# Last attention layer of a fused eight-layer kernel: which engine adds the exponentials, when VectorE folds them, and when GpSimd copies keys, queries and values

**Profiler page.** How to read it: one execution, slowest core, us unless ns; L and a number is a source line. 1 busy time by engine, 2 the same in 40 slices (tenths; PEclk the granted TensorE clock), 3 DMA queues, 4 the chain that set the end, 5 groups by cost and what they waited for, 6 DMA issues and landing times.

```text
span 1860.0 us, 30812 instructions
## 1 busy us (share of the span) xinstructions
PE 1677.5 (90%) x11456; PEld 987.6 (53%) x11456; DVE 1409.4 (76%) x2377; ACT 1024.4 (55%) x1502; POOL 692.9 (37%) x319
## 2 busy tenths in 40 slices
PE   5999999989999999589898899998879899999997
PEld 2666666656666658245454455454446344544453
DVE  3666676446565541699999999999964699898986
ACT  3555666556666663255555565565544655555542
POOL 2000023024323400277677677766621133333321
PEclk9999999999999999799999999999979999999999
DMA  4010016002221110202012021120110000000000
GB/s 110 34 51 35 34 37 155 21 34 68 78 72 52 63 39 1 68 8 73 15 59 71 2 73 38 35 73 1 56 53 31 1 34 33 34 34 26 30 12 5
DMA packets 24143, 81.46 MB, mean 44 GB/s; under 512 B 3717, under 2 KB 10934, under 8 KB 24000
## 3 DMA queue, kind: packets, MB, share of 16 engines
q1 hardware_dynamic: 20976, 71.94, 11.5%
q0 software_dynamic: 3024, 7.60, 1.6%
HBM read 60.86 MB, written 18.66 MB: 43 GB/s over the span
## 4 chain that ended last, share of the span: by engine, by line
PE 49%; DVE 25%; issue 16%; ACT 5%; POOL 4%; SPq 0%; DVEq 0%; DMA 0%; POOLq 0%; ACTq 0%
PE TR L898 9%; PE PS L882 7%; PE PS L1014 6%; DVE m L2263 5%; PE PO L916 4%; DVE VV L2267 4%; DVE ACC L2267 3%; PE PM L1050 3%; PE PO L1050 3%; PE PS L846 3%; DVE ACC L2113 2%; PE TR L1442 2%; DVE ST L1977 2%; POOL ST L721 2%; PE PS L841 2%
## 5 line engine op out<-in xcount | busy, mean ns | idle before, releaser
L721 POOL TENSOR_SCALAR ST<-ST,limit 128x1500 f32<-128x1500 f32 x54 | 219.7, 4068 | 179.0 <-DVE limit L2329 179.0
L898 PEld LDWEIGHTS TR<-ident,ST 112*125 112x125 f32 x1536 | 192.3, 190 | 61.5 <-issue 59.6
L898 PE MATMUL TR<-ident,ST 112*125 112x112 f32 x1536 | 221.5, 280 | 0.7 <-ACT ST L1585 0.7
L1585 ACT ACTIVATE ST<-TR 125x448 f32<-125x448 f32 x256 | 139.0, 544 | 151.1 <-PE TR L898 151.1
L810 PE MATMUL TR<-ones,ident 128*128 128x448 f32 x434 | 186.8, 564 | 28.1 <-DVE VV L2299 13.4
L2263 DVE MAX8 m<-VV 128x8 f32<-128x750 f32 x224 | 203.2, 929 | 0.0
L1576 ACT ACTIVATE ST<-ST,least_r 112x1500 f32<-112x1500 f32 x128 | 196.8, 1538 | 5.4 <-DVE least_r L1977 5.3
L593 POOL TENSOR_TENSOR QP<-ACC,hm 128x672 f32<-128x672 f32 x15 | 19.6, 1307 | 457.6 <-PE PS L882 346.2
L725 POOL TENSOR_TENSOR ST<-ST 128x1500 f32<-128x1500 f32 x54 | 181.9, 3368 | 15.1 <-POOL ST L721 15.1
L1664 ACT ACTIVATE ST<-PS 125x448 f32<-125x448 f32 (+1 forms) x208 | 112.5, 543 | 130.2 <-PE PS L1014 126.1
L1014 PE MATMUL PS<-QP,KTT 128*125 128x448 f32 (+1 forms) x416 | 171.8, 549 | 4.4 <-ACT ST L1664 3.6
(11 more groups left out here) (346 smaller groups left out, 3142.8 us busy)
## 6 DMA issues: line engine op xcount, KB each, us to landing
NAT<-in_ctx SPq DMA_DIRECT2D x20, 750.0 KB
CT<-ctx_transposed SPq DMA_DIRECT2D x12, 750.0 KB, 10.8
ctx_transposed<-CT SPq DMA_DIRECT2D x8, 750.0 KB, 4.1
ctx_normal<-NAT SPq DMA_DIRECT2D x8, 750.0 KB
NAT<-ctx_normal SPq DMA_DIRECT2D x8, 750.0 KB
ctx_transposed<-QB SPq DMA_DIRECT2D x8, 750.0 KB, 10.9
KTT<-ctx_transposed SPq DMA_DIRECT2D x8, 750.0 KB, 4.3
VV<-ctx_normal SPq DMA_DIRECT2D x8, 750.0 KB
```

What stands on the lines that cost most here:

```text
L721: pool.tensor_scalar(P[:, k % 2, :], SC[:, k % 2, :], limit[:, k % 2:k % 2 + 1], None, ALU.is_ge).then_inc(S("reached"), 1)
L898: mm = pe.transpose(TR[0:CK, (k + r) % 2, m * PAIR:(m + 1) * PAIR], RP[0:PAIR, k % RING, c * CK:(c + 1) * CK], ident[0:PAIR, 0:PAIR])
```

**Starting point.**

| | before |
|---|---|
| median of 3 runs (lowest to highest) | 1861.52 us (1858.14 to 1861.53) |
| the profiled execution | 1861.68 us, span 1860.0 us |
| granted TensorE clock, mean of the span | 0.976 of full speed |
| PE busy | 1677.5 us (90%) |
| VectorE (DVE) busy | 1409.4 us (76%) |
| ScalarE (ACT) busy | 1024.4 us (55%) |
| GpSimd (POOL) busy | 692.9 us (37%) |
| in 1600 to 1700 us, inside the last attention layer | PE 97.44, DVE 90.76, ACT 50.86, POOL 28.73 us busy of 100 |

**Task.**

```python
def _L3_xattn_ref(x, latents, ...):          # x: context (8, 1500, 128), latents (8, 56, 128)
    xn = _layernorm(x, ln1_w, ln1_b)
    latn = _layernorm(latents, ln2_w, ln2_b)
    q = latn @ Wq
    kv = jnp.concatenate([xn, latn], axis=1) @ Wkv
    k, v = jnp.split(kv, 2, axis=-1)
    q, k, v = (heads(q), heads(k), heads(v))
    weight = jnp.einsum('bhld,bhnd->bhln', q * scale, k * scale)
    weight = jax.nn.softmax(weight, axis=-1)
    out = jnp.einsum('bhln,bhnd->bhld', weight, v)
    return out.transpose(0, 2, 1, 3).reshape(b, l, INNER) @ Wo
```

**Change tried.** GpSimd keeps only the first addition of a unit (chunks 0 to 3 plus 4 to 7, into `EA`). VectorE takes over the latents' exponentials (the thirteenth chunk). VectorE's one addition of chunks 8 to 11 over all of `EA` at the end of the slot is split in two halves and moved into `fold`, and the addition that halves `EA` moves the other way, from `fold` to the end of the slot (`halve`). GpSimd's copies of the latents' keys, queries and values wait for a spread maximum (`max_spread3`) in place of a finished weighing (`weighed3`), and its additions stand one unit later in its order of work. Two semaphores at the kernel's start are merged into one, and the count of marks per turn is raised from 32 to 36.

```diff
-MARKS = 32
+MARKS = 36
...
             def keys_queries(b, par):
 
                 if not isinstance(b, int):
-                    stand(pool, S("weighed3"), 2 * b - 3 + WEIGHED)
+                    stand(pool, S("max_spread3"), 2 * b - 2)
...
             def values(b, par):
 
                 if not isinstance(b, int):
-                    stand(pool, S("weighed3"), 2 * b - 2 + WEIGHED)
+                    stand(pool, S("max_spread3"), 2 * b)
...
                 stand(pool, S("exp_made3"), 3 * u + 2)
-                pool.tensor_tensor(EA, SU[0:CK, up, 0:4, :], SU[0:CK, up, 4:8, :], ALU.add).then_inc(S("part_added3"), 1)
-                stand(pool, S("exp_made3"), 3 * u + 3)
-                stand(pool, S("part_added3"), u + 1)
-                pool.tensor_tensor(EA[0:NQ, 0, :], EA[0:NQ, 0, :], SU[0:NQ, up, CH, :], ALU.add).then_inc(S("added3"), 1)
+                pool.tensor_tensor(EA, SU[0:CK, up, 0:4, :], SU[0:CK, up, 4:8, :], ALU.add).then_inc(S("added3"), 1)
...
             add_exponentials(0, 0)
-            add_exponentials(1, 1)
             with pool.Fori(1, NB // 2) as i:
                 for par in range(2):
                     b = 2 * i + par
                     keys_queries(b, par)
+                    add_exponentials(2 * b - 3, 1)
                     add_exponentials(2 * b - 2, 0)
                     values(b, par)
-                    add_exponentials(2 * b - 1, 1)
-            for u in (UNITS - 2, UNITS - 1):
+            for u in (UNITS - 3, UNITS - 2, UNITS - 1):
                 add_exponentials(u, u % 2)
...
-                def fold(cnt, u):
-
+                def halve(u):
+
+                    stand(dve, S("added3"), u + 1)
+                    dve.tensor_tensor(EA[:, 0:2, :], EA[:, 0:2, :], EA[:, 2:4, :], ALU.add).then_inc(S("halved3"), 1)
+
+                def fold(cnt, u, up):
+
+                    stand(dve, S("halved3"), u + 1)
+                    stand(dve, S("exp_made3"), 3 * u + 3)
+                    dve.wait_ge(chain, cnt.mark(dve.tensor_tensor(EA[:, 0:2, :], EA[:, 0:2, :], SU[0:CK, up, 8:10, :],
+                                                                  ALU.add)))
+                    dve.wait_ge(chain, cnt.mark(dve.tensor_tensor(EA[0:NQ, 0, :], EA[0:NQ, 0, :], SU[0:NQ, up, CH, :],
+                                                                  ALU.add)))
+                    dve.tensor_tensor(EA[:, 0:2, :], EA[:, 0:2, :], SU[0:CK, up, 10:12, :], ALU.add)\
+                       .then_inc(S("all_added3"), 1)
                     stand(dve, S("all_added3"), u + 1)
-                    dve.wait_ge(chain, cnt.mark(dve.tensor_tensor(EA[:, 0:2, :], EA[:, 0:2, :], EA[:, 2:4, :], ALU.add)))
                     dve.tensor_tensor(EA[:, 0, :], EA[:, 0, :], EA[:, 1, :], ALU.add).then_inc(S("joined3"), 1)
...
                     if not last:
                         join_max((s + 1) % 2, running)
-                    stand(dve, S("added3"), u + 1)
-                    dve.tensor_tensor(EA, EA, SU[0:CK, s % 2, 8:12, :], ALU.add).then_inc(S("all_added3"), 1)
+                    halve(u)
```

More of the change, by code:

```diff
@@ L566, in _ @@
                                     base=0, pattern=[[-1, 128]], channel_multiplier=1))
-            pool.nop().then_inc(S("ident_made"), 1)
+            pool.nop().then_inc(S("pool_made"), 1)
             link(pool.memset(pm[:, :], 1.0))
@@ L730, in _ @@
             top_queries(0, 1)
-            pool.memset(VN[:, :, :, 0:1], 1.0).then_inc(S("ones_made"), 1)
+            pool.memset(VN[:, :, :, 0:1], 1.0).then_inc(S("pool_made"), 1)
             for k in range(NT):
@@ L1371, in project_q @@
                 pe.wait_ge(S("q_ready"), layer + 1)
-            pe.wait_ge(S("ident_made"), 1)
+            pe.wait_ge(S("pool_made"), 1)
             pe.wait_ge(S("rows_clear"), 2)
@@ L1840, in top_act @@
                 right_out(0, 2)
-                act.wait_ge(S("ones_made"), 1)
+                act.wait_ge(S("pool_made"), 2)
                 values_in(0)
@@ L2188, in slot @@
                     if drain:
-                        fold(cnt, u - 1)
+                        fold(cnt, u - 1, (s - 1) % 2)
                         output(u - 2, i, 1, s % 2)
```

**Estimate beforehand.** The loop through fold, shift, exponentials, chunk 4's copy and TensorE was to bound the slot: 14 slots of 0.8 us make 11 us, copies add about 3, the tail returns about 2, 12 us slower: 1873 us, 1858 to 1883 in 8 of 10.

**After the run.** The edit cost 0.59% of the run time.

| | before | after |
|---|---|---|
| median (lowest to highest) | 1859.83 us (1857.04 to 1861.53, 4 runs) | 1872.2 us (1870.55 to 1873.33, 4 runs) |
| ratio, 95% interval | | 1.0059 (1.0047 to 1.0071) |
| span of the profiled execution | 1860.0 us | 1871.6 us |

By the medians the kernel is 12.4 us slower (their quotient, 1.0067, lies inside the interval), by the profiled spans 11.6 us. The medians of before here include one run more than the table ahead of the prediction.

The account below looks back on a forecast made before the run.

Parts of the forecast that it names:

- two loops were nearly equal: Last attention layer, slot of some 23 us: VectorE's own work against column maximum, fold, shift, exponentials, chunk 4's copy and TensorE.
- the fold would grow by 1.75 us: VectorE between the maximum's diagonal and the shift: extra additions of 1.08 and 0.62 us, about 1.75 us with the waits.
- TensorE stall 1.4 us: TensorE before chunk 7's score: chunk 4's copy comes later, slack is 0.36 us, so some 1.4 us stall in each slot.
- the earlier column maximum returns 0.6 us: End of the slot: a shorter large addition ahead of the column maximum on VectorE returns about 0.6 us.
- 0.8 forecast: Net loss per slot: stall of 1.4 us less 0.6 us returned; 14 slots make 11 us.
- the relieved running maxima give nothing: VectorE's two running maxima, 3.59 us beside GpSimd: relieving them helps only VectorE, which then has slack.
- GpSimd's copies cost some 0.5 us in every second slot: GpSimd's copies move into the fold; a collision costs perhaps 0.5 us in every second slot, about 3 us in all.
- the tail returns 2 us: End of the layer: the tail no longer waits for GpSimd's latents and returns about 2 us.
- 14 had been forecast: Loss over the 14 slots: 11 us from stall less earlier maximum, and about 3 us from GpSimd's copies.
- The rival that had been named: TensorE does not stall at chunk 7, VectorE's loop alone counts: 0.5 us a slot gained, about 1854 us; faster 0.17.

**Why the prediction was right.**

The forecast was 12 us slower, at 1873 us; measured were 12.4 us more, at 1872.2 us. The cause is the one that was named. VectorE's longer fold (the additions of the exponentials' sums) stands between the column maximum and the shift, and everything behind it, exponentials and ScalarE's copy of chunk 4 of the next scores out of its PSUM bank, comes later. TensorE needs that bank for the score of chunk 7 and stands idle there, 1.03 us in a slot without GpSimd's copies and 1.72 us in one with them, waits that the kernel before does not show. Of the 12 us the longer fold makes about 8 (with GpSimd's copies and order put back alone the kernel took 1868.31 us, and the kernel before, run beside it, 1860.41 us); the copies that now meet the fold make the other 4. With only ScalarE's order changed, so that chunk 4 was copied ahead of the second part of the exponentials, the idle time went and the changed kernel took 1857.35 us instead of 1872.2, with VectorE's work untouched; the same edit in the kernel before, which has no such stall, made it 19 us slower, so the order of the copies is no gain by itself. With the large addition put back to the end of the slot, which shortens the fold by 1.1 us but leaves VectorE's total nearly as it is, the kernel took 1860.58 us, equal to before (ratio 1.0001, 0.9991 to 1.0011).

Point by point:

- That two loops were nearly equal, VectorE's own work and the one through fold, shift, exponentials, one copy and TensorE: the second is as named, the first is not. After, plain slots take 23.69 us and the chain of waits is the second loop. Before, they took 23.06 us; the chain left VectorE after the diagonal (the matrix of column maxima that TensorE spreads), ran through TensorE's work for 15 us (1605.94 to 1620.90) and came back through VectorE's running maxima, while VectorE waited 0.79 us in each plain slot. "Nearly equal" can be estimated: without the 1.89 us by which the shift moved, the second loop's 23.69 us are 21.80, about 1.3 us less than the slot before.
- That the fold would grow by 1.75 us and TensorE stall 1.4 us: the mechanism is right, the stall was sized too large. The shift starts 1.89 us later after the diagonal. From the end of the diagonal to chunk 7's matmul it was 8.44 us before (1605.88 to 1614.32, the seventh of the eight matmuls from 1612.06) and is 9.63 us after (1609.49 to 1619.12): 1.2 us more. The slack had been read at the load of the weights, 0.36 us behind the copy. But an unhindered TensorE loads 0.38 us ahead of the matmul (1613.94 and 1614.32), and after a wait load and matmul start together (1643.50 and 1643.51), so the slack that counted was 0.74 us.
- That the earlier column maximum returns 0.6 us: borne out. It came 0.70 us after the end of the transposes before and comes 0.04 us after it now. The net is 0.63 us in a plain slot, against 0.8 forecast.
- That the relieved running maxima give nothing, because VectorE then has slack: borne out. Two maxima of 896 columns that took 3.59 us together now take 1.09 us each, and VectorE spends the gain waiting: 0.41 us between them and 0.47 us ahead of the column maximum.
- That GpSimd's copies cost some 0.5 us in every second slot, 3 us in all: near in sum, otherwise distributed. With copies and order put back alone the kernel took 1868.31 us, 3.9 us less: in the changed kernel they cost about 0.7 us in each of six slots. But not all of that is new. In the slot with copies but no projection they cost 0.7 us before (23.77 against 23.06) and 0.7 us after (24.39 against 23.69), so nothing is added. In the slot with the projection they were free before, in a gap of 3.75 us of VectorE, and now cost 0.67 us (27.85 us, where 27.18 were measured with them put back). That slot also grew by 0.93 us where it holds no copies of keys and queries (26.26 to 27.19), 0.3 us more than a plain slot; why stays open.
- That the tail returns 2 us: this step missed. From the last column maximum to the addition of the final bias it took 34.18 us before and 34.95 us after. The last fold does end sooner behind the last shift (5.97 against 7.67 us), but the last slot has its own longer fold ahead of the shift, 1.89 us. What did come back lay at the other end: the first slot, which has no fold, shrank from 23.12 to 21.44 us.

That the sum came out so close is in part luck, because two sizes erred in opposite directions: 14 slots gave 11.34 us where 14 had been forecast, and the ends gave about nothing where 2 us back had been forecast.

The rival that had been named, in which TensorE does not stall and VectorE's loop alone counts, had 1854 us. With the stall removed by the changed copy order the kernel took 1857.35 us, and after the first slot VectorE waits there 0.47 us at most in any slot without the projection: such a kernel exists, and it is the stall that keeps the change from being it. The rival's gain was sized too large: 0.5 us a slot, where a plain slot went from 23.06 to 22.81 us.

**What to carry to other kernels.**

Work moved on a busy engine has to be priced by what waits for the instruction right behind it, and not by the engine's total: here 1.9 us more ahead of the shift cost about 8 us over the layer, and 12 us with GpSimd's copies moved into the same stretch, though nearly the same additions, with 1.1 us of them put behind the running maxima, cost nothing. Follow each loop from one engine to the next until it closes, and compare the loops' slack, since a loop that no chain of waits shows may be close behind, here by an estimated 1.3 us of 23. And a remedy belongs to the kernel in which the stall exists: the same change of ScalarE's order took 15 us off the changed kernel and added 19 us to the one before.

**What the runs showed of the hardware.**

- A maximum of two SBUF tiles on VectorE and an addition of two SBUF tiles on GpSimd did not run beside each other. With the copy of chunk 4 moved ahead in the kernel before, GpSimd's addition ran from 1622.56 to 1626.55, and VectorE's maximum, started at 1625.00, ended at 1627.50, 0.95 us behind GpSimd's end, close to the 1.08 us that it takes alone. The Trainium skill, page "SBUF — State Buffer", section "Summary: rules for kernel authors", says that if VectorE has two SBUF inputs while a GpSimd operation reads SBUF, the second to issue is blocked until the first has finished; the trace agrees.
- VectorE's shift, which has one input in PSUM, runs beside the same GpSimd addition undisturbed: 1.96 us beside it (1615.36, GpSimd from 1613.32 to 1617.31 in the kernel before), and 3.95 us for the two shifts of the same width ahead of it (1607.46), which ran without it.
- When TensorE had waited for a bank, the load of the weights started together with the first matmul (1643.50 and 1643.51 in the kernel after); unhindered it ran one matmul, 0.38 us, ahead (1613.94 and 1614.32 in the kernel before). A slack read at the load is too small by that much.
